# A gated attention and MLP block with the instruction order of every engine changed

### What is the reference?

```python
def _L0_xattn_ref(queries, keys, values, valid_length, Wq, Wk, Wv, Wo):   # 16 heads of 16, 77 keys
    q, k, v = split(queries @ Wq), split(keys @ Wk), split(values @ Wv)
    attn = softmax(einsum('bhqd,bhkd->bhqk', q, k))
    return merge(einsum('bhqk,bhkd->bhqd', attn, v)) @ Wo
def _L0_ffn_ref(x, W1, b1, W2, b2):                 # 256 -> 1024 -> 256
    h = gelu(einsum('bsd,fd->bsf', x, _ternary(W1)) + b1)
    return einsum('bsf,df->bsd', h, _ternary(W2)) + b2
# _ternary(w) = clip(round(w / mean|w|), -1, 1)
x = x + tanh(g_xattn[0]) * _L0_xattn_ref(_layernorm(x), ctx, ctx, ..., Wq, Wk, Wv, Wo)
x = x + tanh(g_ffn[0]) * _L0_ffn_ref(_layernorm(x), W1, b1, W2, b2)
```

### What was edited?

The lists of GpSimd, ScalarE, VectorE and TensorE are put in another order. No call is added or removed, except one wait of GpSimd ahead of the float16 parts of the values, which the new order needs. `gelu_table()` stands last in ScalarE's list.

```diff
--- before.py
+++ after.py
@@ -299,6 +299,7 @@
             def values_high_low():
 
                 pool.wait_ge(v_set, 1)
+                pool.wait_ge(pool_chain, N_CONST["V"])
                 nc.gpsimd.tensor_copy(V_hi[:, :, :], V_pair[:, :, :]).then_inc(v_hi_set, 1)
                 pool.wait_ge(v_hi_set, 1)
                 nc.gpsimd.tensor_tensor(V_lo[:, :, :], V_pair[:, :, :], V_hi[:, :, :], ALU.subtract).then_inc(v_lo_set, 1)
@@ -325,40 +326,38 @@
             pool.wait_ge(pool_chain, done[0])
             chain(nc.gpsimd.tensor_tensor(mask4[:, :], kmask[:, 0:4], kmask[:, 4:8], ALU.add))
             selectors()
+            inverse_deviation(0, 0, 0)
             chain(nc.gpsimd.memset(ctx_left[:, :, :, LH:], 0.0))
             chain(nc.gpsimd.memset(KL_hi[:, :, LH:], 0.0))
+            inverse_deviation(0, 0, 1)
             chain(nc.gpsimd.memset(KL_lo[:, :, LH:], 0.0))
             chain(nc.gpsimd.memset(zeros[:, :], 0.0))
             assert done[0] == N_CONST["sel"], done
             band(lmask[:, :].rearrange("p (s a) -> p s a", s=2), [[-P // 2, 2], [-NL, HQ]], [[P // 2, 2], [NL, HQ]], NL)
             band(pmask[:, :], [[-KP, 2]], [[KP, 2]], KP)
             assert done[0] == N_CONST["masks"], done
-            inverse_deviation(0, 0, 0)
-            inverse_deviation(0, 0, 1)
-            inverse_deviation(0, 1, 0)
-            inverse_deviation(0, 1, 1)
-            left_keys(KL_hi, kT_hi, kT_hi_set, kl_hi_set)
-            left_keys_for_maxima()
             pool.wait_ge(pool_chain, done[0])
-
             for V, mask, r, b in v_kinds:
                 chain(nc.gpsimd.tensor_copy(V[:, :, DH].rearrange("p (a b) -> p a b", b=b),
                                             mask[:, :].unsqueeze(1).broadcast_to([r, HEADS // b, b])))
             assert done[0] == N_CONST["V"], done
-
+            left_keys(KL_hi, kT_hi, kT_hi_set, kl_hi_set)
+            inverse_deviation(0, 1, 0)
+            inverse_deviation(0, 1, 1)
+            values(0)
             left_keys(KL_lo, kT_lo, kT_lo_set, kl_lo_set)
+            left_keys_for_maxima()
             pair_keys_low()
-            values(0)
+            values_high_low()
             values(1)
-            values_high_low()
             probs_low(0, 1)
             probs_low(1, 0)
             inverse_deviation(1, 0, 0)
             inverse_deviation(1, 0, 1)
             inverse_deviation(1, 1, 0)
             inverse_deviation(1, 1, 1)
+            output_base(0)
             output_base(1)
-            output_base(0)
 
         @block.scalar
         def _(act):
@@ -470,17 +469,16 @@
                 copy(h_hi[c][:, 2 * i:2 * i + 2, :], h_f[c][:, 2 * i:2 * i + 2, :], h_hi_set[c])
 
             act.dma_start(ctx_s[:, :, :], ctx).then_inc(in_ctx, 16)
-
             context_rows()
+            selectors_copy()
             first_tokens_T(0)
             keys_T()
-            selectors_copy()
             pair_keys_high(3)
             first_tokens_T(1)
+            first_queries_high(0)
+            pair_keys_high(2)
             values_copy(0)
             values_copy(1)
-            first_queries_high(0)
-            pair_keys_high(2)
             pair_keys_high(1)
             pair_keys_high(0)
             first_queries_high(1)
@@ -495,56 +493,56 @@
             exponentials(0, 1)
             exponentials(0, 2)
             exponentials(0, 0)
-            exponentials(0, 3)
             probs_high(0, 1)
             probs_high(0, 2)
+            exponentials(0, 3)
+            probs_high(0, 0)
             weight_size(1, W2_s, in_w2, 0)
             maxima_T(1)
-            probs_high(0, 0)
+            weight_size(1, W2_s, in_w2, 1)
+            weight_size(1, W2_s, in_w2, 2)
             exponentials(1, LEFT)
+            gate_tanh()
             exponentials(1, 0)
             exponentials(1, 1)
             probs_high(1, 0)
             probs_high(1, 1)
-            gate_tanh()
             exponentials(1, 2)
             output_T(0, 0)
             probs_high(1, 2)
             output_T(0, 1)
             exponentials(1, 3)
-            weight_size(1, W2_s, in_w2, 1)
-            weight_size(1, W2_s, in_w2, 2)
             weight_size(1, W2_s, in_w2, 3)
             output_T(1, 0)
+            x2_T(0)
             output_T(1, 1)
-            x2_T(0)
-            gelu_table()
             gelu(0, 0)
             gelu(0, 1)
+            hidden_high(0, 0)
             gelu(0, 2)
             gelu(0, 3)
             gelu(0, 4)
-            hidden_high(0, 0)
+            gelu(0, 5)
             hidden_high(0, 1)
-            gelu(0, 5)
-            gated_bias()
+            hidden_high(0, 2)
             x2_T(1)
-            hidden_high(0, 2)
             gelu(0, 6)
             gelu(0, 7)
+            hidden_high(0, 3)
+            gated_bias()
             gelu(1, 0)
             gelu(1, 1)
             gelu(1, 2)
             hidden_high(1, 0)
             gelu(1, 3)
             gelu(1, 4)
-            hidden_high(0, 3)
+            hidden_high(1, 1)
             gelu(1, 5)
-            hidden_high(1, 1)
+            gelu(1, 6)
             hidden_high(1, 2)
-            gelu(1, 6)
             gelu(1, 7)
             hidden_high(1, 3)
+            gelu_table()
 
         @block.vector
         def _(dve):
@@ -667,12 +665,11 @@
                     nc.vector.scalar_tensor_tensor(y[c][:, j, :], y_bank[c][j][:, 0:D], tg[:, 1:2], y[c][:, j, :],
                                                    ALU.mult, ALU.add).then_inc(y_set[c], 1)
 
+            nc.vector.memset(ones[:, :], 1.0).then_inc(ones_set, 1)
             nc.vector.memset(warm[:, :], 0.0).then_inc(warm_set, 1)
-            nc.vector.memset(ones[:, :], 1.0).then_inc(ones_set, 1)
-            nc.vector.memset(ones_h[:, :], 1.0).then_inc(ones_set, 1)
             for c in range(HALVES):
                 nc.vector.memset(nm[c][:, :, :, :], 0.0).then_inc(nm_zero, 1)
-
+            nc.vector.memset(ones_h[:, :], 1.0).then_inc(ones_set, 1)
             statistics(0, 0, 0, x_s[0], in_x[0], 16)
             variance(0, 0, 0)
             statistics(0, 0, 1, x_s[0], in_x[0], 16)
@@ -682,30 +679,29 @@
             statistics(0, 1, 0, x_s[1], in_x[1], 16)
             variance(0, 1, 0)
             statistics(0, 1, 1, x_s[1], in_x[1], 16)
+            keys_low()
             variance(0, 1, 1)
+            first_queries_low(0)
             normalize(0, 1, 0, x_s[1], xn[1])
             normalize(0, 1, 1, x_s[1], xn[1])
-            first_queries_low(0)
-            keys_low()
             first_queries_low(1)
             maxima(0, 0)
+            leftover_maxima(0)
             maxima(0, 1)
-            leftover_maxima(0)
             all_maxima(0)
             second_queries_low()
             maxima(1, 0)
             maxima(1, 1)
             leftover_maxima(1)
             all_maxima(1)
-            weight_scale(0)
             probs_low(0, 2)
             probs_low(0, 0)
+            weight_scale(0)
             nearest(0, W1_s, 0)
             nearest(0, W1_s, 1)
             ternary(0, W1_t, 0)
             head_outputs(0, 0)
             head_outputs(0, 1)
-            ternary(0, W1_t, 1)
             probs_low(1, 1)
             probs_low(1, 2)
             residual(0, 0)
@@ -713,35 +709,36 @@
             residual(0, 1)
             variance(1, 0, 0)
             statistics(1, 0, 1, x2[0], x2_set[0], 2)
+            ternary(0, W1_t, 1)
+            variance(1, 0, 1)
             head_outputs(1, 0)
-            variance(1, 0, 1)
-            head_outputs(1, 1)
             normalize(1, 0, 0, x2[0], x2n[0])
             normalize(1, 0, 1, x2[0], x2n[0])
             weight_scale(1)
+            head_outputs(1, 1)
+            x2_low(0)
             nearest(1, W2_s, 0)
-            x2_low(0)
             residual(1, 0)
             statistics(1, 1, 0, x2[1], x2_set[1], 1)
+            ternary(1, W2_t, 0)
+            variance(1, 1, 0)
             residual(1, 1)
-            variance(1, 1, 0)
             statistics(1, 1, 1, x2[1], x2_set[1], 2)
-            ternary(1, W2_t, 0)
             variance(1, 1, 1)
-            nearest(1, W2_s, 1)
+            hidden_low(0, 0)
             normalize(1, 1, 0, x2[1], x2n[1])
             normalize(1, 1, 1, x2[1], x2n[1])
-            hidden_low(0, 0)
             hidden_low(0, 1)
+            nearest(1, W2_s, 1)
             x2_low(1)
             ternary(1, W2_t, 1)
             hidden_low(0, 2)
+            hidden_low(0, 3)
             hidden_low(1, 0)
-            hidden_low(0, 3)
             hidden_low(1, 1)
             hidden_low(1, 2)
+            outputs(0)
             hidden_low(1, 3)
-            outputs(0)
             outputs(1)
 
         @block.tensor
@@ -1020,28 +1017,28 @@
 
             keep_busy(11)
             fill(2, 0, (ones_set, 2))
+            token_transposes(0, 0)
+            token_transposes(0, 1)
             keys()
+            first_query(0)
             values(0)
-            token_transposes(0, 0)
             values(1)
```

(64 more changed lines are left out.)

### What does the profiler show before the change?

The page is one execution under the profiler, slowest core; times in us unless marked ns, Lnnn a source line. Parts: engine busy times, 40 slices in busy tenths (PEclk is TensorE's granted clock), DMA queues, the critical chain, the costliest instruction groups (busy, mean ns, idle before and its releaser), DMA issues.

```text
span 54.8 us, 1359 instructions; the slowest of 8 cores (54.2 to 54.8 us)
## 1 busy us (share of the span) xinstructions
PE 49.6 (91%) x473; PEld 41.0 (75%) x473; DVE 38.3 (70%) x87; ACT 36.7 (67%) x89; POOL 19.7 (36%) x59
## 2 busy tenths in 40 slices
PE   1999999997999999879999999999998999999900
PEld 1999998885584648657898796688877989898600
DVE  3335237366993259988989999899987985768630
ACT  1814003995985799942999992499999899990000
POOL 3757832978970000800043026101835940000000
PEclk9999999999999999999999999999999999999999
DMA  0695899989940000000000000000000000000352
GB/s 0 163 286 141 251 287 281 323 291 323 305 191 12 0 0 0 6 0 0 12 0 0 0 0 6 0 12 0 0 0 0 0 0 0 0 12 0 102 189 91
DMA packets 2023, 4.50 MB, mean 82 GB/s; under 512 B 224, under 2 KB 992, under 8 KB 1760
## 3 DMA queue, kind: packets, MB, share of 16 engines
q1 hardware_dynamic: 1872, 4.33, 25.9%
q10 hardware_dynamic: 144, 0.08, 0.5%
HBM read 3.89 MB, written 0.52 MB: 80 GB/s over the span
## 4 chain that ended last, share of the span: by engine, by line
PE 85%; DVE 8%; issue 2%; DVEq 0%
PE psum L1016 13%; PE psum L997 13%; PE psum L753 9%; PE psum L946 9%; PE psum L971 6%; DVE nm_pair L584 4%; PE psum L795 4%; PE psum L803 4%; PE psum L816 3%; PE psum L906 3%; PE psum L760 3%; PE psum L766 2%; PE psum L786 2%; PE psum L958 2%; PE psum L835 2%; PE psum L778 2%
## 5 line engine op out<-in xcount | busy, mean ns | idle before, releaser
L660 DVE TENSOR_TENSOR h_lo<-h_f,h_hi 128x512 f16<-128x512 f32 x8 | 6.4, 821 | 1.8 <-ACT h_hi L366 1.8
L1016 PE MATMUL psum<-W_t,h_hi 128*128 128x256 f16 x32 | 7.2, 273 | 0.2 <-issue 0.2
L1016 PE MATMUL psum<-W_t,h_lo 128*128 128x256 f16 x32 | 7.2, 272 | 0.0
L465 ACT ACTIVATE h_f<-psum,small_s 128x256 f32<-128x256 f32 x16 | 7.0, 476 | 0.2
L434 ACT ACTIVATE probs<-psum 128x512 f32<-128x512 f32 x10 | 5.3, 604 | 1.4 <-PE psum L912 1.4
L308 POOL TENSOR_TENSOR p_lo<-probs,p_hi 128x512 f16<-128x512 f32 x2 | 2.3, 1158 | 10.7 <-ACT p_hi L366 10.7
L997 PE MATMUL psum<-x2T_hi,W_t 128*128 128x256 f16 x32 | 6.1, 273 | 0.0
L997 PE MATMUL psum<-x2T_lo,W_t 128*128 128x256 f16 x32 | 6.1, 273 | 0.0
L753 PE MATMUL psum<-ones 128*128 128x128 f32 x22 | 5.1, 428 | 1.1 <-DVE ones L671 1.1
L584 DVE TENSOR_REDUCE nm_pair<-psum 128x16 f32<-128x1024 f32 x4 | 4.7, 1216 | 1.6 <-PE psum L835 1.6
L753 PEld LDWEIGHTS psum<-ones 128*128 128x128 f32 x22 | 4.8, 331 | 1.1 <-DVE ones L671 1.1
(11 more groups left out here) (133 smaller groups left out, 126.0 us busy)
## 6 DMA issues: line engine op xcount, KB each, us to landing
W_s<-W SPq DMA_DIRECT2D x2, 1024.0 KB, 10.5
x_s<-x SPq DMA_DIRECT2D x2, 256.0 KB, 4.3
out<-y SPq DMA_DIRECT2D x4, 128.0 KB, 1.8
Wk_s<-Wk SPq DMA_DIRECT2D x1, 256.0 KB, 4.0
Wv_s<-Wv SPq DMA_DIRECT2D x1, 256.0 KB, 5.1
Wq_s<-Wq SPq DMA_DIRECT2D x1, 256.0 KB, 5.4
Wo_s<-Wo SPq DMA_DIRECT2D x1, 256.0 KB, 9.8
small_s<-small SPq DMA_DIRECT2D x1, 133.0 KB, 9.1
```

The costliest lines, as they stand in the source:

```text
L465: nc.scalar.activation(h_f[c][:, f, :], f_bank[n % 3][:, 0:TOK], ACT.Gelu, bias=b1[:, f:f + 1]).then_inc(gelu_done, 1)
L660: nc.vector.tensor_tensor(h_lo[c][:, 2 * i:2 * i + 2, :], h_f[c][:, 2 * i:2 * i + 2, :], h_hi[c][:, 2 * i:2 * i + 2, :], ALU.subtract).the ...
L1016: ins = nc.tensor.matmul(y_bank[c][j][:, 0:D], part[c][:, f, cols], W2_t[:, f, :], start=(f == 0 and part is h_hi), stop=(f == FT - 1 and ...
```

### What were the times without the change?

| | |
|---|---|
| time, median of 3 runs | 56.7 us (56.68 to 56.94) |
| span of the profiled execution | 54.8 us on the slowest core (54.2 to 54.8 over the 8 cores) |
| time of the profiled execution itself | not among the records; the span stands beside the 56.7 us |
| TensorE busy | 49.6 us, 91% |
| VectorE, ScalarE, GpSimd busy | 38.3, 36.7, 19.7 us |
| chain that ended last | TensorE 85%, VectorE 8%, issue 2% |
| granted TensorE clock | 9 tenths or more in all 40 slices |

### What did the forecast say?

The prediction took TensorE to bound the kernel and summed 56.7 - 0.4 + 0.5 + 0.1 = 56.9 us; as the matmuls between might absorb some stalls, it gave 56.8 us, with 56.1 to 57.4 us.

### Did it help?

The kernel now needs 3.9% more time.

The kernel became slower: 58.93 and 59.01 us against 56.53 to 56.94 us before, ratio 1.039 (95% interval 1.035 to 1.043), about 2.2 us. In some executions of these kernels whole groups of cores run at a mean granted clock near 0.85 and the time is longer by some us more; such executions (two of the four of the new kernel, at 61.27 and 61.79 us, and none of the four of the kernel before) are left out of every ratio here, and the others are called undisturbed.

What follows compares the result with a forecast made beforehand.

Steps and rivals of the forecast that it cites:

- earlier middle: From max_scores(0) on: the 0.35 us TensorE wait goes, maxima of half 1 start about 0.4 us sooner; -0.4 us.
- Gelu: Second stage: table load directly ahead of gelu(0, 0), hidden_high(0, 0) after two Gelus, so mlp_in waits; +0.5 us.
- x2_low(1): Ahead of mlp_in(1, 0): nearest(1, W2_s, 1) now precedes it, less one mlp_out moved ahead of it; +0.1 us.
- max_scores(0) finds its inputs ready: TensorE at 12.40 us: transposes ahead of keys and sooner ScalarE copies should end the 0.35 us wait for masked keys.
- Reordering removes no operation, so only stalls can come or go: Whole kernel: the prediction's premise, with TensorE busy 49.6 of 54.8 us and holding 85% of the chain of waits.
- its old time: ScalarE, second stage: first Gelu put at 37.6 us, as before, although TensorE is 0.4 us ahead.
- the prediction's own way to the other side: ScalarE reaches its first Gelu 0.4 us sooner, second-stage stalls vanish, earlier gain stays: 56.3 us; faster by over 0.5%: 0.34.
- the two stalls of mlp_in that it named: TensorE, second stage: with three banks for the results, mlp_in(0, 5) and (0, 6) wait; part of the +0.5 us.

Runs made afterwards that it cites:

- the two runs with a late x: First half of x loaded third, behind Wk and Wv: new kernel 62.37 and 62.65 us, ratio 1.0985; same with TensorE's first seven calls in old order 60.77 us.

### Why was the prediction wrong?

Forecast were 56.8 us, as good as no change, in a range of 56.1 to 57.4 us, from three terms: -0.4 us from an earlier middle, +0.5 us from Gelu, +0.1 us from a later x2_low(1). Measured were 58.93 and 59.01 us.

**The main cause.** The new order puts the two token transposes of half 0, which need x loaded, its statistics, the deviation on GpSimd and the normalization, ahead of the keys, which need only loads. Before, TensorE ran from the fillers straight into the keys on seven of the eight cores; now it stands ahead of the transposes: 0.2 to 1.0 us and then about 0.5 us on six cores, not at all on one, and 1.48 and 0.50 us on the one where x came late. On that core the granted clock then falls to 0.55 between 9 and 12 us, and it ends at 57.1 us where the others end at 54.3 to 54.9; the slowest of eight is the time. With only TensorE's first seven calls back in their old order the kernel took 56.73 us, ratio 1.0006 to the kernel before. With the new order kept and three useless products added at the start, which shorten or fill the wait, it took 56.78 us, ratio 0.9985. With three of them taken out it took 58.80 us, 3.3% more than the kernel before, and seven cores of eight were slow. And with only those seven calls moved in the kernel before, a core fell to the same clock of 0.970 and the same 57.1 us although its x was in time.

**The step that failed** is the move of the token transposes ahead of the keys, from which the prediction took a gain (max_scores(0) finds its inputs ready) and gave the transposes' own wait no price. The rows of the kernel before had it. Three of core 0, and one of core 5:

```profile
3.69 0.43 DVE L553 BATCH_NORM_STATS2 stats<-x_s 128x6 f32<-128x256 f32 x1 [1.78 <-DMA x_s<-x]
...
6.42 1.46 PE L786 MATMUL psum<-ctx_s,Wk_s 128*128 128x77 f32 x8
...
8.63 0.38 PE L778 MATMUL psum<-ident,xn 128*128 128x128 f32 x2
```

```profile
5.86 1.09 PE L786 MATMUL psum<-ctx_s,Wk_s 128*128 128x77 f32 x8 [0.39 <-DMA Wk_s<-Wk]
```

On core 0 the statistics began at 3.69 us and TensorE was free of fillers at 6.42; with the 2.14 us from statistics to transpose that the new order shows, that leaves 0.6 us in hand (6.42 - 3.69 - 2.14), for a load whose arrival differed by 0.87 us over the cores of the one profile (3.69 to 4.56). On core 5 TensorE was free at 5.47 us (5.86 - 0.39) and the statistics began at 4.23, so the same sum is 0.9 us short. In the old order 2.2 us of keys and values stood between (6.42 to 8.63), and held it.

**"Reordering removes no operation, so only stalls can come or go"** missed that a stall can cost more than its length. The core that got x late was 2.67 us behind an undisturbed one at the first max_scores; 1.45 us of this was there at the first transpose, and 1.2 us came behind it, at the lower clock. With three products fewer at the start, a core that kept its clock went from its first transpose to the first max_scores in 6.09 us; the late core took 7.74 us, which puts the lower clock at 1.65 us (an estimate).

**The earlier middle (-0.4 us)** was right in direction and too small: on an undisturbed core the maxima of half 1 started 0.67 us sooner (19.13 against 19.80). max_scores(0) did find its inputs ready, and the 0.35 us gap ahead of it went, but it began no sooner, at 12.88 us against 12.75: the transposes had stood 0.21 and 0.50 us at the head of the list, and the last transposes of half 1, which had come behind the first max_scores, now run ahead of them. They are this row of the chain of waits before:

```profile
13.16 0.37 PE psum L778 x2
```

So part of the gain is that this 0.37 us of work no longer stands behind 12.88 us. Which call gave the rest, between 12.9 and 19.1 us, was not tested.

**Gelu (+0.5 us)** was half right. The table load did fall directly ahead of the first Gelu (1.28 us at 35.92) and needed no wait of its own, but the first Gelu came at 37.21 us, 0.4 us sooner, not at its old time: the load began 0.16 us sooner and the one-element Gelu no longer stood behind it. That the first Gelu might come 0.4 us sooner was the prediction's own way to the other side. Of the two stalls of mlp_in that it named one came, 0.35 us.

**x2_low(1) (+0.1 us)** did not come: it began at 42.11 us, against 42.17.

These later terms together gave the undisturbed core 0.35 us at the last residual (52.18 against 52.53), and the run with TensorE's first seven calls in their old order says what they are worth in the time of eight cores: nothing measurable, ratio 1.0006 (0.9975 to 1.0037).

### What carries over to other kernels?

An engine whose list opens with a call that hangs on a load and a chain of other engines takes the whole spread of that load; put what needs the least first, and read the load's arrival on every core, not on the slowest one alone. Before moving a call ahead on TensorE, subtract: when will its last input be there, when is TensorE free, and what fills the difference. With eight cores and a metric of the slowest, one core in eight that stalls is the whole result, so look at the spans by core before looking at lines.

### What did the runs show of the hardware?

Adding work can take time away: against the kernel before, the new kernel is 3.9% slower with 11 products at its start, 0.15% faster (no change) with 14, and 3.3% slower with 8. The three more cost 0.77 us in the mean of the eight cores, since many of them ran at the full clock; on cores whose clock had not risen, the three from 8 to 11 took 1.28 us (the fillers behind them begin at 4.70 and at 5.98 us).

The column of the granted clock does not show all of it. On four cores of the run with 8 products it read 1.00 from the start, and yet two transposes took 0.66 us where they take 0.41 at full clock. Durations of one form, compared between cores, showed the lower clock where the column did not.

Which core falls is not told by the length of its wait alone. Waits of 0.89 us (with 8 products) and of 1.36 us (with the transposes moved ahead in the kernel before) were followed by the lower clock, while waits of 1.50, 1.54, 1.57 and even 1.86 us left other cores at 1.00. The ten waits of 2.4 us and more, all in the two runs with a late x, were every one followed by it. What else decides it, these runs do not show.
